# Score and maximum matmuls of an attention and MoE block written as four 32-column tiles

## The chip, the core and the metric

The kernel runs on one core of one Trainium2 chip. Its engines work side by side, each on its own instruction stream, and wait for each other through semaphores: TensorE (PE, matmuls; its weight loads are shown as PEld), VectorE (DVE), ScalarE (ACT), GpSimd (POOL) and the DMA queues issued from SyncE (SP). The metric is the device time of one execution in microseconds.

## The reference

Sixteen sequences of 512 tokens, 128 features. One block adds attention and a mixture of experts, both on the same normalised input:

```
xn = layernorm(x)
attention: 16 heads of 8 features; q, k, v = split(xn @ Wqkv.T + bqkv)
           softmax(q @ k.T / sqrt(8)) @ v, then @ Wo.T + bo
experts:   gate = softmax(xn @ gate_w + gate_b); top 2 of 8
           gelu(gelu(xn @ w1 + b1) @ w2 + b2) @ w3 + b3 of each, weighted
out = x + attention + experts
```

All of it is float32.

## The kernel before

A batch is one sequence; `batches(body)` runs 16 of them on every engine. Before the loop come the layer norm, the projections of the first three batches, the gate, and the maxima of batch 0.

**Scores.** q and k are each split into three bf16 parts, and the products of parts are stacked along the contraction: 9 x 8 = 72 rows (`STACK`), so that one bf16 matmul gives a score at float32 precision. Three further rows of q hold the negative row maximum in three bf16 parts (`SROWS` = 75), so that the score matmul at L891 leaves "score minus maximum" in PSUM, keys on partitions and 512 queries in columns. ScalarE turns it into probabilities (L678, 1024 columns at a time).

**Maxima.** They must be known before. So while batch b is in attention, TensorE also computes the scores of batch b + 1 with queries on partitions (`max_tiles`, L705: 16 heads x 4 chunks = 64 tiles of 128 x 512), into three PSUM banks in turn (two of `psM`, and `psX`), and VectorE reduces each (L955). A tile waits until the reduction of the tile three back is done (`s_mx`). After the 64th, VectorE splits the maxima (`split_max`, L961 to L968), TensorE turns them (`max_turn`, L734), and they reach `qstack` by way of DRAM.

**PV.** `pv_unit` (L717) multiplies the float32 probabilities of four heads by v. Each head's v has 32 columns, and the four matmuls go to column blocks 0, 32, 64 and 96 of the array through `tile_position=(0, 32 * j)`, and to those PSUM partitions of one bank. The trace shows a float32 matmul as two, so a unit has eight.

**Order.** `body` on TensorE runs 16 units of four heads x 128 keys. By hand the order in a unit is: two score matmuls, a maximum tile, two score matmuls, a maximum tile, then PV of the unit before, then the other two or three maximum tiles. The 64 maximum tiles are spread over 15 units (`MAX_UNITS`), four to a unit and five in four of them. A score pair waits for the exponential that read the same half of `psS` a unit earlier (`s_exp`). After the units come the steps of `between`: the turned maxima, the last PV, projections for later batches, output turns (`out0` to `out3`, L758), `att_turn`, `wo` (L766); in batches 4 to 9 these are mixed with twelve slots of expert work (L777, L785, L795, L805). All of those are plain, full-width matmuls. The last batch has no maximum tiles.

Of the kernel before, what the change touches and what calls it, by code (L numbers as in the profile page):

```python
# [21 lines left out]
P = 128  # L22
# [6 lines left out]
STACK = SPLITS * SPLITS * HD  # L29
SROWS = STACK + SPLITS  # L30
# [15 lines left out]
def build_block_kernel(nc, x, wq, wk, wv, wo, bq, bk, bv, bo, gate_w, gate_b, wall, ident, tri, iota, prio, out):  # L46

    with ExitStack() as ctx:
        def sb(name, shape, dt=F32):
            return ctx.enter_context(nc.sbuf_tensor(name, shape, dt))  # L50

        def sem(name):
            return ctx.enter_context(nc.semaphore(name))
# [17 lines left out]
        qstack = [sb(f"qstack{i}", [P, HEADS, SEQ], BF16) for i in range(2)]  # L71
        kstack = [sb(f"kstack{i}", [P, HEADS, SEQ], BF16) for i in range(2)]
# [46 lines left out]
        psS = ctx.enter_context(nc.psum_tensor("psS", [P, 4, 512], F32))  # L119
# [3 lines left out]
        max_banks = [psM[:, 0, :], psM[:, 1, :], psX[:, :]]  # L123
# [40 lines left out]
        s_mxmm, s_mx, s_mp = sem("s_mxmm"), sem("s_mx"), sem("s_mp")  # L164
# [30 lines left out]
        def between(b, moe):  # L195
            if not moe:
                return [(a, None) for a in AUX if (has_qk(b) or a not in ("xq_turn", "q_proj", "k_proj"))
                        and (has_next(b) or a not in ("max_turn", "v_proj"))]
            aux = [(a, None) for a in AUX_MOE]
            steps = aux[0:3] + [("slot_turn", 0), aux[3], ("slot_turn", 1), ("up", 0)] + aux[4:6]  # L200
            aux = aux[6:]
            for t in range(PER):
                steps.append(("mid", t))
                if t + 1 < PER:
                    steps.append(("up", t + 1))
                if t + 2 < PER:
                    steps.append(("slot_turn", t + 2))

                if t == 0 or len(aux) >= PER - t:
                    steps.append(aux.pop(0))  # L210
                steps.append(("down", t))
            return steps + aux
# [12 lines left out]
        def has_next(b):  # L225
            return b + 1 < NB
# [464 lines left out]
        def _(pe):  # L691
            def turn_rows(dst, rows, done):
                for c in range(CH):
                    mm = pe.transpose(dst[:, c * P:(c + 1) * P], rows[:, c, :], ident_s[:, :])
                mm.then_inc(done, 1)

            def max_tiles(g, pair, par, first, last):

                for i in range(first, last):
                    h, c = i // CH, i % CH  # L700
                    if i % (QUAD * CH) == 0:
                        pe.wait_ge(s_stack[par][h // QUAD], 32 * (pair + 1))
                    if i >= 3:
                        pe.wait_ge(s_mx, 4 * HEADS * g + i - 2)
                    pe.matmul(max_banks[i % 3], qstack[par][0:STACK, h, c * P:(c + 1) * P],  # L705
                              kstack[par][0:STACK, h, :], start=True, stop=True).then_inc(s_mxmm, 1)

            def pv_unit(b, par, u):
                q, kc = u // CH, u % CH
                pe.wait_ge(s_exp, 2 * UNITS * b + 2 * u + 2)  # L710
                if kc == 0 and q:
                    pe.wait_ge(s_ot, 4 * b + q)
                if u == 0:
                    pe.wait_ge(s_res, AHEAD + b)
                for j in range(QUAD):
                    h = QUAD * q + j
                    mm = pe.matmul(psV[32 * j:32 * (j + 1), :], v_s[par][:, kc, 9 * h:9 * h + 32],  # L717
                                   probs[:, u % CH, j, :], start=(kc == 0), stop=(kc == CH - 1),
                                   tile_position=(0, 32 * j))
                mm.then_inc(s_pvu, 1)  # L720
                return mm
# [92 lines left out]
            for g in range(3):  # L814
# [7 lines left out]
                if g == 0:  # L822
                    for c in range(CH):
                        mm = pe.matmul(psM[:, 0, c * P:(c + 1) * P], xqT[:, c * P:(c + 1) * P], wv_s[:, :],
                                       start=True, stop=True)
# [33 lines left out]
            for h in range(HEADS):  # L859
                gate(GATES_FIRST + h)  # L860
                max_tiles(0, 0, 0, CH * h, CH * (h + 1))
# [6 lines left out]
            for i, m in enumerate((tri_b, ones_b)):  # L868
                mm = pe.matmul(psM[:, i, :], m, pair_b, start=True, stop=True)
# [4 lines left out]
            def body(b, i, par, moe):  # L874
                pe.wait_ge(s_mrow, 16 * (b + 1))
                tiles = [min(4 * HEADS, 4 * HEADS * u // MAX_UNITS) for u in range(UNITS + 1)]
                for u in range(UNITS):
                    q, kc = u // CH, u % CH
                    cuts = [min(tiles[u] + n, tiles[u + 1]) for n in range(3)] + [tiles[u + 1]]
                    for half in range(2):  # L880
                        if u == 0 and half == 1:

                            if moe:
                                pe.wait_ge(s_y, AHEAD + PER * (b - MOE0))
                            elif b >= MOE1:
                                pe.wait_ge(s_y, AHEAD + ETILES)
                        if u:
                            pe.wait_ge(s_exp, 2 * UNITS * b + 2 * u + half - 1)
                        for j in range(2 * half, 2 * half + 2):
                            h = QUAD * q + j  # L890
                            mm = pe.matmul(psS[:, j, :], kstack[par][0:SROWS, h, kc * P:(kc + 1) * P],  # L891
                                           qstack[par][0:SROWS, h, :], start=True, stop=True)
                        mm.then_inc(s_st, 1)
                        if u == 0 and half == 0:

                            pe.wait_ge(s_v, b + 1)
                            pe.wait_ge(s_qf, min(b + 3, NB))
                            pe.wait_ge(s_kf, min(b + 3, NB))
                        if has_next(b):
                            max_tiles(b + 1, i + (par + 1) // 2, 1 - par, cuts[half], cuts[half + 1])  # L900
                    if u:
                        pv_unit(b, par, u - 1)
                    if has_next(b):
                        max_tiles(b + 1, i + (par + 1) // 2, 1 - par, cuts[2], cuts[3])
                for kind, t in between(b, moe):
                    step(kind, t, b, par, moe)

            batches(body)


# [250 lines left out]
```

## Time and profile before

| | |
|---|---|
| median of 3 runs | 1272.31 us |
| range of the runs | 1268.19 to 1274.86 us |
| profiled execution | 1272.77 us |
| its span, first to last instruction | 1271.0 us |
| mean granted TensorE clock | 0.959 of full |
| PE, DVE, ACT, POOL busy | 92%, 66%, 57%, 40% |

The profile comes from one execution. Busy times of PE overlap, because a matmul is recorded until its result is out while the next already streams: a bf16 matmul of 512 columns has a record of 0.38 us, and its successor starts about 0.22 us after it. Distances between starts are therefore what counts, and a merged row of n matmuls ends with the record of the last. A table of stretches gives, after the stretch and its length, the busy us of PE, PEld, DVE, ACT and POOL in this order, then PE's granted clock, the DMA share and GB/s.

### The profile page before, as it was taken

The numbers are of one execution on the slowest core, as the hardware profiler recorded it, in microseconds if no ns is written. First come the engines' busy times: TensorE is split into PE (matmuls) and PEld (weight loads), VectorE is DVE, ScalarE is ACT, GpSimd is POOL, SyncE is SP. The second block draws the span as 40 slices with busy tenths as digits, with TensorE's granted clock in tenths as the row PEclk, the third lists the DMA queues.
The fourth block names the chain that finished last, engine by engine and source line by source line (L and its number), as shares of the span: only waits on it lengthen the run. The fifth ranks groups of instructions, "written<-read, shape, count | busy, mean of one in ns | idle before, by whom it ended". The sixth has DMA issues, their size and how long they took to land.

```text
span 1271.0 us, 18456 instructions
## 1 busy us (share of the span) xinstructions
PE 1172.3 (92%) x6562; PEld 559.0 (44%) x6562; DVE 836.8 (66%) x1618; ACT 724.2 (57%) x970; POOL 508.8 (40%) x604
## 2 busy tenths in 40 slices
PE   3385999999999999999999999999999999999986
PEld 2131232323326835844843853863862333323321
DVE  4988879787794285276277268258249788797800
ACT  2120567676675475476466466456557667675655
POOL 4613877776512002001000100200218788878751
PEclk9665899999999999999999999999999999999979
DMA  6891236456373573672763663664654536354110
GB/s 249 264 306 46 65 96 192 133 145 192 87 230 105 172 228 83 195 230 57 219 209 80 198 207 80 193 196 113 178 184 115 177 100 199 93 162 107 51 49 9
DMA packets 137195, 190.43 MB, mean 150 GB/s; under 512 B 13536, under 2 KB 107488, under 8 KB 137056
## 3 DMA queue, kind: packets, MB, share of 16 engines
q1 hardware_dynamic: 128912, 172.46, 45.2%
q0 software_dynamic: 8192, 16.79, 4.6%
q8 instruction: 53, 0.87, 0.3%
q14 instruction: 38, 0.31, 0.1%
HBM read 111.87 MB, written 73.92 MB: 146 GB/s over the span
## 4 chain that ended last, share of the span: by engine, by line
PE 82%; DVE 11%; POOL 2%; ACT 2%; DMA 2%; issue 1%; SPq 1%; POOLq 0%; DVEq 0%
PE psV L717 18%; PE psS L891 16%; PE psM L705 12%; PE psS L795 10%; PE psX L705 6%; PE psS L805 5%; PE psS L785 5%; DVE mx L955 4%; DVE xn L948 2%; PE psS L777 1%; PE psS L758 1%; PE psV L766 1%; PE psM L746 1%; ACT probs L678 1%; PE psX L741 1%
## 5 line engine op out<-in xcount | busy, mean ns | idle before, releaser
L678 ACT ACTIVATE probs<-psS 128x1024 f32<-128x1024 f32 x512 | 495.0, 1021 | 212.7 <-PE psS L891 212.7
L955 DVE TENSOR_REDUCE mx<-psM 128x1 f32<-128x512 f32 x688 | 449.9, 684 | 47.5 <-PE psM L705 45.5
L891 PE MATMUL psS<-qstack,kstack 75*128 75x512 bf16 x1024 | 307.7, 386 | 10.0 <-DMA qstack<-max_rows 8.8
L717 PE MATMUL psV<-probs,v_s 128*32 128x512 f32 x2048 | 277.2, 613 | 0.6 <-ACT probs L678 0.6
L705 PE MATMUL psM<-kstack,qstack 72*128 72x512 bf16 x688 | 256.6, 396 | 10.0 <-DVE mx L955 9.7
L955 DVE TENSOR_REDUCE mx<-psX 128x1 f32<-128x512 f32 x336 | 229.6, 683 | 18.7 <-PE psX L705 17.8
L632 ACT ACTIVATE h<-psS,w_e 128x256 f32<-128x256 f32 x288 | 120.9, 471 | 153.0 <-PE psS L795 151.4
L891 PEld LDWEIGHTS psS<-qstack,kstack 75*128 75x128 bf16 x1024 | 97.9, 99 | 138.4 <-ACT probs L678 24.6
L705 PEld LDWEIGHTS psM<-kstack,qstack 72*128 72x128 bf16 x688 | 60.9, 97 | 218.3 <-DVE mx L955 170.0
L519 POOL DMA_INDIRECT w_e<-slot_outs,slots x128 | 121.9, 952 | 80.7 <-ACT probs L678 47.2
L1001 DVE COPY xT<-psS 128x256 f32<-128x256 f32 x72 | 30.6, 425 | 166.8 <-PE psS L777 166.8
L509 POOL DMA_INDIRECT slot_rows<-xn,slots x128 | 123.0, 961 | 38.7 <-issue 33.7
L795 PE MATMUL psS<-h,w_e 128*128 128x256 f32 x576 | 136.2, 379 | 0.0
L705 PE MATMUL psX<-kstack,qstack 72*128 72x512 bf16 x336 | 132.3, 394 | 3.2 <-DVE mx L955 3.0
L546 POOL TENSOR_TENSOR xres<-xres,bo_s 128x512 f32<-128x512 f32 x16 | 20.5, 1282 | 268.0 <-DMA xres<-in_x 267.9
L438 POOL TENSOR_SCALAR parts<-qk_f 128x512 bf16<-128x512 f32 x28 | 17.3, 618 | 260.6 <-issue 242.8
L795 PEld LDWEIGHTS psS<-h,w_e 128*128 128x128 f32 x576 | 104.2, 190 | 14.2 <-ACT h L632 3.0
L717 PEld LDWEIGHTS psV<-probs,v_s 128*32 128x32 f32 x2048 | 40.7, 109 | 100.8 <-issue 96.8
L805 PE MATMUL psS<-w_e,h 128*128 128x128 f32 x576 | 80.2, 282 | 0.2
L785 PE MATMUL psS<-xT,w_e 128*128 128x256 f32 x288 | 73.9, 379 | 0.0
L705 PEld LDWEIGHTS psX<-kstack,qstack 72*128 72x128 bf16 x336 | 32.7, 97 | 92.4 <-DVE mx L955 73.1
L805 PEld LDWEIGHTS psS<-w_e,h 128*128 128x128 f32 x576 | 69.8, 191 | 4.4 <-ACT h L632 1.4
(149 smaller groups left out, 878.4 us busy)
## 6 DMA issues: line engine op xcount, KB each, us to landing
w_e<-in_wall SPq DMA_DIRECT2D x72, 578.0 KB, 4.0
stack_rows<-parts SPq DMA_DIRECT2D x84, 384.0 KB
qstack<-stack_rows SPq DMA_DIRECT2D x64, 288.0 KB
kstack<-stack_rows SPq DMA_DIRECT2D x64, 288.0 KB
slot_rows<-h SPq DMA_DIRECT2D x18, 512.0 KB, 9.4
xs<-slot_rows SPq DMA_DIRECT2D x72, 128.0 KB, 3.8
slot_outs<-ys SPq DMA_DIRECT2D x72, 128.0 KB, 3.8
stack_rows<-probs SPq DMA_DIRECT2D x12, 384.0 KB
```

Source lines behind the costliest of these rows:

```text
L509: pool.indirect_dma_start(out=xs_d, out_offset=bass.IndirectOffsetOnAxis(ap=slots[:, k, t:t + 1], axis=0), in_=xn[:, t, :], in_offset=None ...
L519: pool.indirect_dma_start(out=gathered[g % 2][:, CH * k + c, :], out_offset=None, in_=ys_d, in_offset=bass.IndirectOffsetOnAxis(ap=slots[: ...
L632: act.activation(dst[:, c, :], psS[:, bank, c * SLOT:(c + 1) * SLOT], ACT.Gelu, bias=w_e[t % WBUFS][:, at + c:at + c + 1]).then_inc(done, 1)
L678: act.activation(probs[:, u % CH, 2 * half:2 * half + 2, :], psS[:, 2 * half:2 * half + 2, :], ACT.Exp, scale=SCALE).then_inc(s_exp, 1)
L705: pe.matmul(max_banks[i % 3], qstack[par][0:STACK, h, c * P:(c + 1) * P], kstack[par][0:STACK, h, :], start=True, stop=True).then_inc(s_mx ...
L717: mm = pe.matmul(psV[32 * j:32 * (j + 1), :], v_s[par][:, kc, 9 * h:9 * h + 32], probs[:, u % CH, j, :], start=(kc == 0), stop=(kc == CH - 1),
L785: mm = pe.matmul(psS[:, 0, c * SLOT:(c + 1) * SLOT], w[:, c * P:(c + 1) * P], xT[t % 2][:, :], start=True, stop=True)
L795: mm = pe.matmul(psS[:, 1, c * SLOT:(c + 1) * SLOT], w[:, at:at + P], h1[:, k, :], start=(k == 0), stop=(k == 1))
L805: mm = pe.matmul(psS[:, 3, c * P:(c + 1) * P], h2[:, k, c * P:(c + 1) * P], w[:, at:at + D], start=(k == 0), stop=(k == 1))
L891: mm = pe.matmul(psS[:, j, :], kstack[par][0:SROWS, h, kc * P:(kc + 1) * P], qstack[par][0:SROWS, h, :], start=True, stop=True)
L955: dve.reduce_max(mx[:, c, h:h + 1], max_banks[(CH * h + c) % 3], AX.X).then_inc(s_mx, 1)
L1001: dve.tensor_copy(xT[t % 2][:, :], psS[:, 2, 0:SLOT]).then_inc(s_xT, 1)
```

## The change

Each score matmul and each maximum matmul, so far one instruction with 128 weight columns, is written as four with 32 weight columns each, at the column blocks 0, 32, 64 and 96, into the same bank's partitions. All four read the same moving operand of 512 columns. Only the fourth increments the semaphore. PV and all other matmuls stay.

```diff
+            def quarters(dst, lhsT, rhs):
+
+                for n in range(4):
+                    mm = pe.matmul(dst[32 * n:32 * (n + 1), :], lhsT[:, 32 * n:32 * (n + 1)], rhs,
+                                   start=True, stop=True, tile_position=(0, 32 * n))
+                return mm
...
-                    pe.matmul(max_banks[i % 3], qstack[par][0:STACK, h, c * P:(c + 1) * P],
-                              kstack[par][0:STACK, h, :], start=True, stop=True).then_inc(s_mxmm, 1)
+                    quarters(max_banks[i % 3], qstack[par][0:STACK, h, c * P:(c + 1) * P],
+                             kstack[par][0:STACK, h, :]).then_inc(s_mxmm, 1)
...
-                            mm = pe.matmul(psS[:, j, :], kstack[par][0:SROWS, h, kc * P:(kc + 1) * P],
-                                           qstack[par][0:SROWS, h, :], start=True, stop=True)
+                            mm = quarters(psS[:, j, :], kstack[par][0:SROWS, h, kc * P:(kc + 1) * P],
+                                          qstack[par][0:SROWS, h, :])
```

No instruction of another engine moves. On TensorE, at the seam from the last steps of a MoE batch (`down` L805, `wo` L766) to the scores of the next, before:

```order
L766 MATMUL psV<-wo_s,attT 128x128 x4
L805 MATMUL psS<-w_e,h 128x128 x4
L891 MATMUL psS<-qstack,kstack 128x512 x2
L705 MATMUL psM<-kstack,qstack 128x512
L891 MATMUL psS<-qstack,kstack 128x512 x2
```

and of the changed kernel, where L700 is the matmul in `quarters`, and `wo` and `down` stand at L773 and L812:

```order
L773 MATMUL psV<-wo_s,attT 128x128 x4
L812 MATMUL psS<-w_e,h 128x128 x4
L700 MATMUL psS<-qstack,kstack 32x512 x8
L700 MATMUL psM<-kstack,qstack 32x512 x4
L700 MATMUL psS<-qstack,kstack 32x512 x8
```

The change of shape from 128 wide to 32 wide now stands between `down` and the first score.

On TensorE in the middle of a batch, from one PV to the next, before:

```order
L717 MATMUL psV<-probs,v_s 32x512 x4
L705 MATMUL psM<-kstack,qstack 128x512 x2
L891 MATMUL psS<-qstack,kstack 128x512 x2
L705 MATMUL psX<-kstack,qstack 128x512
L891 MATMUL psS<-qstack,kstack 128x512 x2
L705 MATMUL psM<-kstack,qstack 128x512
L717 MATMUL psV<-probs,v_s 32x512 x4
```

and of the changed kernel, with PV at L724:

```order
L724 MATMUL psV<-probs,v_s 32x512 x4
L700 MATMUL psM<-kstack,qstack 32x512 x8
L700 MATMUL psS<-qstack,kstack 32x512 x8
L700 MATMUL psX<-kstack,qstack 32x512 x4
L700 MATMUL psS<-qstack,kstack 32x512 x8
L700 MATMUL psM<-kstack,qstack 32x512 x4
L724 MATMUL psV<-probs,v_s 32x512 x4
```

The order is the same; every row between two PVs has four times as many instructions, and all of them have PV's shape.

On TensorE at the end of a batch, from the last maximum tiles to the first step behind the last PV, before:

```order
L705 MATMUL psM<-kstack,qstack 128x512
L891 MATMUL psS<-qstack,kstack 128x512 x4
L717 MATMUL psV<-probs,v_s 32x512 x4
L734 MATMUL psX<-ident_b,mparts 48x128 x4
L717 MATMUL psV<-probs,v_s 32x512 x4
L694 MATMUL psX<-ident_s,xq_rows 128x128 x4
```

and of the changed kernel:

```order
L700 MATMUL psM<-kstack,qstack 32x512 x4
L700 MATMUL psS<-qstack,kstack 32x512 x16
L724 MATMUL psV<-probs,v_s 32x512 x4
L741 MATMUL psX<-ident_b,mparts 48x128 x4
L724 MATMUL psV<-probs,v_s 32x512 x4
L694 MATMUL psX<-ident_s,xq_rows 128x128 x4
```

The turned maxima and the last PV keep their forms and neighbours; only what stands ahead of the last but one PV is in quarters.

## Rows read from the trace of the kernel before

**Rows 1.** The page: busy us and share of the span; chain that ended last.
```profile
PE 1172.3 (92%) x6562; PEld 559.0 (44%) x6562; DVE 836.8 (66%) x1618; ACT 724.2 (57%) x970; POOL 508.8 (40%) x604
...
PE psV L717 18%; PE psS L891 16%; PE psM L705 12%; PE psS L795 10%; PE psX L705 6%; PE psS L805 5%; PE psS L785 5%; DVE mx L955 4%; DVE xn L948 2%; PE psS L777 1%; PE psS L758 1%; PE psV L766 1%; PE psM L746 1%; ACT probs L678 1%; PE psX L741 1%
```

**Rows 2.** The page, groups: count | busy us, mean ns | idle before, what ended it.
```profile
L678 ACT ACTIVATE probs<-psS 128x1024 f32<-128x1024 f32 x512 | 495.0, 1021 | 212.7 <-PE psS L891 212.7
L955 DVE TENSOR_REDUCE mx<-psM 128x1 f32<-128x512 f32 x688 | 449.9, 684 | 47.5 <-PE psM L705 45.5
L891 PE MATMUL psS<-qstack,kstack 75*128 75x512 bf16 x1024 | 307.7, 386 | 10.0 <-DMA qstack<-max_rows 8.8
L717 PE MATMUL psV<-probs,v_s 128*32 128x512 f32 x2048 | 277.2, 613 | 0.6 <-ACT probs L678 0.6
```

**Rows 3.** Timeline of PE, batch 10: start us, length us, engine, line, operation.
```profile
948.27 1.07 PE L717 MATMUL psV<-probs,v_s 128*32 128x512 f32 x8
...
950.80 0.38 PE L705 MATMUL psM<-kstack,qstack 72*128 72x512 bf16 x1
951.11 1.07 PE L717 MATMUL psV<-probs,v_s 128*32 128x512 f32 x8
952.11 0.39 PE L705 MATMUL psX<-kstack,qstack 72*128 72x512 bf16 x1
...
953.28 0.39 PE L705 MATMUL psX<-kstack,qstack 72*128 72x512 bf16 x1
...
954.26 1.07 PE L717 MATMUL psV<-probs,v_s 128*32 128x512 f32 x8
```

**Rows 4.** Timeline of weight loads and reductions, the same stretch.
```profile
950.15 0.32 PEld L891 LDWEIGHTS psS<-qstack,kstack 75*128 75x128 bf16 x2
...
950.90 1.28 DVE L955 TENSOR_REDUCE mx<-psM 128x1 f32<-128x512 f32 x2
951.11 0.16 PEld L717 LDWEIGHTS psV<-probs,v_s 128*32 128x32 f32 x8 [0.43 <-issue]
...
952.54 0.69 DVE L955 TENSOR_REDUCE mx<-psX 128x1 f32<-128x512 f32 x1 [0.35 <-PE psX L705]
```

**Rows 5.** Timeline of PE, end of batch 11, then the first scores of batch 12.
```profile
1048.61 1.02 PE L741 MATMUL psX<-xqT,wk_s 128*128 128x512 f32 x2
1049.47 1.15 PE L766 MATMUL psV<-wo_s,attT 128*128 128x128 f32 x8
1050.46 0.60 PE L891 MATMUL psS<-qstack,kstack 75*128 75x512 bf16 x2
```

**Rows 6.** Timeline of all engines, end of batch 10's units.
```profile
983.24 1.07 PE L717 MATMUL psV<-probs,v_s 128*32 128x512 f32 x8
...
987.45 0.23 DVE L968 TENSOR_TENSOR mparts<-mr,mparts 128x64 bf16<-128x64 f32 x1
...
987.79 0.24 PEld L734 LDWEIGHTS psX<-ident_b,mparts 128*48 128x48 bf16 x4 [1.77 <-issue]
...
988.13 0.16 PEld L717 LDWEIGHTS psV<-probs,v_s 128*32 128x32 f32 x8
...
989.13 0.42 PEld L694 LDWEIGHTS psX<-ident_s,xq_rows 128*128 128x128 f32 x4 [0.84 <-issue]
```

**Rows 7.** Timeline of PE and ACT, start of batch 10.
```profile
942.06 0.60 PE L891 MATMUL psS<-qstack,kstack 75*128 75x512 bf16 x2
...
942.69 3.77 ACT L678 ACTIVATE probs<-psS 128x1024 f32<-128x1024 f32 x4 [0.38 <-PE psS L891]
...
944.68 0.60 PE L891 MATMUL psS<-qstack,kstack 75*128 75x512 bf16 x2
...
945.44 0.64 PE L717 MATMUL psV<-probs,v_s 128*32 128x512 f32 x4
```

**Rows 8.** Stretch, length, busy us (x count) by engine, clock, DMA; prologue, last batch.
```profile
75.00:117.00 42.00, 31.14 (x67) 6.64 (x66) 39.65 (x75) 3.26 (x5) 9.87 (x10) 0.54 0.54 193
...
1232.00:1255.00 23.00, 21.93 (x133) 4.36 (x136) 0.00 (x0) 21.48 (x24) 0.00 (x0) 1.00 0.00 1
```

## Prediction

> **What bounds the kernel now.** I read the page first: TensorE (PE) is busy 92% of the span, VectorE (DVE) 66%, ScalarE (ACT) 57%, and of the chain that ended last 18% lies on PV matmuls (L717), 16% on scores (L891) and 12 and 6% on the maxima (L705) [rows 1]. So PE sets the pace, and this change touches 2048 of its matmuls: 1024 scores and 1024 maxima. The groups by line give the other two engines that could take over: an exponential of 1021 ns (two per unit) and a maximum reduction of 684 ns (four or five per unit) [rows 2].
>
> Then the timeline of one stretch of attention, which repeats in every batch. A unit with four maximum tiles lasts 2.84 us from PV start to PV start, one with five 3.15 us [rows 3]. From the last plain matmul to PV it is 0.31 us (950.80 to 951.11), and from the PV start to the next plain matmul 1.00 us. The seven steps between plain bf16 matmuls share the rest, 2.84 - 0.31 - 1.00 = 1.53: 0.218 each; the first one behind PV is a little longer, so I take 0.217 (two records of 0.38 fill 0.60 [rows 5]). Both seams of PV hold a loss of tile switching:
> - Entry: 0.31 - 0.217 = 0.093 us.
> - Exit: eight weight loads of 0.109 start within 0.16 us [rows 4], so quarters start (0.16 - 0.109)/7 = 7 ns apart. The eight matmuls take 1.07 us [rows 3] and the last record 0.59 as that of any late fp32 pass (the mean of both passes is 613 ns [rows 2]), so pass two starts 1.07 - 0.59 - 0.02 = 0.455 us after pass one. A plain fp32 pass of 512 columns streams in 1.02 - 0.59 = 0.43 us [rows 5], so pass two starts when the last quarter of pass one has streamed (3 x 7 ns later than the first). By the same rule the PV would end its streaming at 2 x 0.454 = 0.908 us; the next matmul comes at 1.00. Loss: 0.092 us.
> The loss is the tile's, not the type's: from plain fp32 (wo, L766) to plain bf16 scores, the last of eight records starts at 1049.47 + 1.15 - 0.28 = 1050.34 and the first score at 1050.46, 0.12 later, its usual step of 0.11 [rows 5]. Plain fp32 behind PV waits 1.00 too (988.13 to 989.13) [rows 6]. What is lost is the load of the weights: next to each other, plain loads start with the matmul before them (950.15), at a switch the load starts only when its own matmul does, after 0.43 to 0.84 us without a load [rows 4, 6].
>
> **What the change removes.** In the attention loop score, maximum and PV matmuls all become 128x32 column tiles. 0.093 + 0.092 = 0.185 us per PV unit goes, where PE is what the next step waits for. One entry of 0.09 us comes in per batch, from plain wo or down to the first scores; the last PV of a batch keeps plain matmuls on both sides.
>
> **What it adds.** Each of the 2048 matmuls becomes four loads of 32 columns and four matmuls, each over the same 512 columns. If they run side by side as PV's quarters do, a group costs one bf16 stream plus the three staggers: 0.217 + 3 x 0.007 = 0.238 us instead of 0.217. bf16 quarters aren't in this trace, so this is bounded: below by no stagger at all, 0.217; above, (a) by the fp32 stream of the same shape, 0.43 + 0.02 = 0.45; (b) by a load that isn't hidden, 0.238 + 0.09 = 0.33; (c) by issue, below. I take 0.238, by the row nearest to it: four PV quarters of 512 fp32 columns stream in 0.43 us, what one plain fp32 pass takes, so four streams at once cost nothing, and an fp32 stream carries the same bytes per ns as a bf16 stream in 0.217.
> The Trainium skill ("TensorE: Matmul & The Clock Gate", Part 3) gives about 4 ns per tile in place of the 7 here; the PV rows disagree with it, and by it the sum would be that of the second rival.
>
> Issue: a unit of eight groups now has 80 PE instructions (8 x 8, and 16 for PV) instead of 32, in 2.8 us: 35 ns for each is all there is. Behind the wait for the maxima's split PE started 4 loads and 4 matmuls at 987.79 and all eight loads of PV by 988.29 - 0.11 = 988.18, 23 instructions in program order, 0.50 us after the wait ended (987.45 + 0.23) [rows 6]: 22 ns each, if none was queued ahead of that wait (L731, with the step of `settle` behind it). The densest long stretch, fp32 wo at one pair per 0.112 us [rows 5], only says at most 56 ns.
>
> **The sum, for one batch with a successor.**
> - Start, first score to first PV, 14 groups: 3.38 us now, 942.06 to 945.44. The second pair of the second unit (944.68) waits for the second exponential, which ends about 942.69 + 0.91 + 1.03 = 944.63 [rows 7]. After: entry 0.09 and the first pair's staggers (0.04) push that wait to about +0.13, and three groups follow (0.71 for 0.76 with PV's old entry): 3.46. **+0.08.**
> - Ten units with four maxima: 8 x 0.238 + 0.908 = 2.81 for 2.84. **-0.28.**
> - Three with five: 9 x 0.238 + 0.908 = 3.05 for 3.15. Now 0.08 of it is a wait for a free bank: the fifth step behind 952.11 (three maxima, two scores: 5 x 0.217 = 1.09) comes at 953.28, 1.17 later, for the reduction of that bank's last tile ends at 952.54 + 0.69 = 953.23 [rows 3, 4]. After the change that reduction is about 0.09 - 0.02 = 0.07 earlier and the matmul without the wait 0.09 - 5 x 0.021 = 0.01 later than 953.20: no wait is left. **-0.30.**
> - Tail: from the PV at 983.24 to the turned maxima at 987.82 the way goes by DVE, three reductions 0.60 apart and four small operations [rows 4, 6]; only PV's exit is on it. **-0.09.** The slower score groups behind it are hidden there.
> Together -0.59, times 15 is -8.9 us. The first batch's maxima (L705, 64 tiles ahead of the loop) are hidden: DVE is busy 39.65 of 42 us there, PE's clock stands at half [rows 8], and 64 groups of twice 0.22 us are 28 us. In the last batch, without maxima, ACT is busy 21.48 of 23 us [rows 8], so of 0.185 - 4 x 0.02 = 0.10 per unit little comes through: -0.5. MoE steps, projections and turns aren't touched.
> Sum -9.4 on a profiled 1272.77 us (span 1271.0): 1263.4. The median of the runs shown is 0.46 lower: **1263 us**, -0.7%.
> A group counts about 121 times per batch on PE's way (14 + 80 + 27), some 1815 in all: each ns of its true cost is 1.8 us of the end. The forecast is the difference of two nearly equal sums, 256 x 0.185 = 47 us of switches against 1815 x 0.021 = 38 us of staggers; its sign hangs on 5 ns.
>
> **Rivals.**
> - *No difference.* A group costs 0.240 to 0.246: 1815 x 0.002 to 0.008 = +4 to +15 on the forecast, 1267 to 1278. For it: any small price of loading four times. 0.16.
> - *Smaller stagger.* Where bf16 quarters start about half as far apart as the PV rows show, 4 ns: group 0.229, PV 0.890; units 2.72 and, held by DVE's banks, 2.98: ten times -0.12, three times -0.17, tail -0.11, start +0.05 is -1.8 per batch, 1245. Against: 7 ns in every PV. 0.07.
> - *The load isn't hidden (slower).* Each group would start as after a switch: 0.33. 1815 x 0.09 = +163: about 1425. It decides as soon as the next group's loads can't start before its own matmuls. Against: PV's second four loads start within 0.16 us, under the running first pass. 0.08. The Trainium skill ("TensorE: Matmul & The Clock Gate", Part 3) says that weight loads overlap running matmuls only where the row group differs; all quarters here share their rows, so by that rule this rival would be the outcome. Neither PV nor the plain loads at 950.15 follow it [rows 4].
> - *Issue binds (slower).* PE's sequencer can't keep 35 ns per instruction. At 40 ns a unit is 3.2 us (+0.39, 195 units, +76: about 1340), at 45 ns +0.8 (1415), at the 56 ns bound +1.7 (1590). The point is 35 ns; for it speaks only that no long stretch here is denser than 56, against it the 22 ns. It would also show if fetching two thirds more instructions stalls. 0.13.
> - *Quarters don't stream side by side in bf16 (slower).* Group 0.45: +0.21 x 1815 = +380, 1645. 0.04.
> The other 0.52 is the forecast, with 1255 to 1267 around it.
>
> **How the numbers follow.** About 0.5% (6 us) is what a measurement of this kernel can tell from no change. Faster: nearly all of 0.52, the 0.07, and little of "no difference": 0.55. Same: 0.17. Slower: 0.28. The range from 1245 holds forecast, small stagger and no difference (0.75) and to reach eight in ten takes in the mild end of the issue case, 40 ns and the like, near 1340; I set 1335.
>
> **What would show it.** Quarter groups: the start of one group to the next, 0.238; if 0.22 no stagger, if 0.33 with the loads late, the load rival; if single quarters of one group start 50 ns or more apart, issue. PV must start 0.24 after the last group's start, and the next group 0.91 after PV's. Units 2.81 and 3.05, turned maxima 4.49 after the last but one PV. DVE idle before reductions falls a little, ACT stays. Wrong at once would be a clock below full in the attention loop, or loads of 32 columns that run one after another.

## Result and profile after

| | before | after |
|---|---|---|
| median | 1273.59 us (4 runs, 1268.19 to 1281.84) | 1237.26 us (4 runs, 1235.63 to 1238.96) |
| profiled execution / its span | 1272.77 / 1271.0 us | 1235.63 / 1233.8 us |
| PE matmuls (and as many weight loads) | 6562 | 12706 |

Ratio of the fast runs 0.9733, 95% interval 0.9691 to 0.9776 (the quotient of the two medians in the table is 0.9715); timed again on another occasion, 0.9763 (0.9730 to 0.9797). The time lies below the forecast's range, which began at 1245 us. The forecast had the sign and a quarter of the size: -9.4 us in its sum, -37 between the two profiled spans. Some 10 of these 37 us do not come from the change, as the last batch and the start of the loop show below; the two ratios say 30 to 34 us.

The page of the changed kernel, busy times and groups (they answer to [rows 1, 2]; L700 is the matmul in `quarters`, L724 PV):

```profile
PE 1117.4 (91%) x12706; PEld 610.3 (49%) x12706; DVE 836.3 (68%) x1618; ACT 719.8 (58%) x970; POOL 509.3 (41%) x604
...
L700 PE MATMUL psS<-qstack,kstack 75*32 75x512 bf16 x4096 | 312.0, 384 | 18.6 <-DMA qstack<-max_rows 16.7
...
L724 PE MATMUL psV<-probs,v_s 128*32 128x512 f32 x2048 | 268.6, 600 | 0.6 <-ACT probs L678 0.6
```

PE is still the bound. A PV matmul has become shorter (613 to 600 ns on average) without being touched, and one wait has grown: that for the maxima on their way through DRAM, from 8.8 [rows 2] to 16.7 us.

The timeline of PE in batch 10 (answers to [rows 3]), a unit with four maxima and one with five:

```profile
928.15 1.03 PE L724 MATMUL psV<-probs,v_s 128*32 128x512 f32 x8
...
930.53 0.39 PE L700 MATMUL psM<-kstack,qstack 72*32 72x512 bf16 x4
930.75 1.03 PE L724 MATMUL psV<-probs,v_s 128*32 128x512 f32 x8
931.61 0.39 PE L700 MATMUL psM<-kstack,qstack 72*32 72x512 bf16 x4
931.83 0.39 PE L700 MATMUL psX<-kstack,qstack 72*32 72x512 bf16 x4
...
932.25 0.61 PE L700 MATMUL psS<-qstack,kstack 75*32 75x512 bf16 x8
932.79 0.40 PE L700 MATMUL psM<-kstack,qstack 72*32 72x512 bf16 x4
...
933.68 1.03 PE L724 MATMUL psV<-probs,v_s 128*32 128x512 f32 x8
```

- A group of four quarters starts 0.22 us after the one before (931.61 to 931.83): **no more than a plain matmul**, not 0.238.
- Last group to PV is 0.22 us (930.53 to 930.75) instead of 0.31, PV to the next group 0.86 instead of 1.00. The unit has 2.60 us (928.15 to 930.75) instead of 2.84: -0.24, all of it at the two seams (0.09 + 0.14).
- The unit with five maxima has 2.93 instead of 3.15. The wait for a bank, which the prediction had dissolved, is still there: 932.79 comes 0.54 behind two groups that take 0.43.

And its weight loads (answers to [rows 4]):

```profile
930.31 0.11 PEld L700 LDWEIGHTS psM<-kstack,qstack 72*32 72x32 bf16 x4
930.53 0.34 PEld L724 LDWEIGHTS psV<-probs,v_s 128*32 128x32 f32 x8
931.18 0.11 PEld L700 LDWEIGHTS psM<-kstack,qstack 72*32 72x32 bf16 x4 [0.31 <-issue]
```

PV's first loads now start with the group ahead of PV (930.53 against 930.75), and the next group's with PV's second pass (931.18 against 931.61). Before, both started together with their own matmul.

**From there to the total.** In batch 5 the stretch from the first score to the first PV went from 3.38 to 3.32 us, that from the last but two PV to the turned maxima from 4.44 to 4.32. With ten units at -0.24 and three at -0.22 that is 0.06 + 2.40 + 0.66 + 0.12 = 3.2 us, and the period of an expert batch indeed fell from 99.1 to 96.0 us, of a plain one (batch 2) from 53.55 to 50.44. Fifteen times 3.1 would be 47 us. What is missing is given back in three places, and in each of them PE waits for something else.

- Batches 0 and 1 together took 115.4 us and take 114.4 (-1 instead of -6). In batch 1 PE waits 2.90 us for a reduction where it waited 1.09, and 1.4 us behind that wait the granted clock is at half for 3.4 us.
- Batches 10 to 13 together took 215.2 us and take 210.1 (-5 instead of -12). In 10, 12 and 13 a small VectorE operation on the way of the maxima is late (its rows are in the last section), PE waits 2.2 to 2.5 us for it, and the granted clock falls to half for 3.4 us at the end of the wait or up to 1.6 us behind it. These three take 53.1 us each, batch 11 takes 50.7. The stretch in batch 10 (the columns are those of [rows 8]; the clock is the 0.50):

```profile
956.80:960.20 3.40, 3.40 (x18) 3.09 (x17) 1.16 (x5) 1.02 (x2) 2.26 (x3) 0.50 0.44 110
```

- Batch 14 took 56.6 and takes 61.2 (+5 instead of -3). Here the wait is seen in PE, GpSimd (POOL) and SyncE's queue (SPq) of the changed kernel:

```profile
1164.03 0.38 PE L741 MATMUL psX<-ident_b,mparts 128*48 128x128 bf16 x4 [0.91 <-DVE mparts L975]
...
1175.37 1.26 POOL L542 TENSOR_TENSOR w_e<-w_e 128x512 f32<-128x512 f32 x1
...
1176.66 0.33 SPq L417 DMA_DIRECT2D out<-w_e  x1
1177.04 0.43 SPq L321 DMA_DIRECT2D max_rows<-mT  x1
...
1182.84 1.47 PE L700 MATMUL psS<-qstack,kstack 75*32 75x512 bf16 x12 [11.41 <-DMA qstack<-max_rows]
```

TensorE has turned the maxima by 1164.4, but their store (L321) is queued behind the store of an output (L417), and that waits for GpSimd's combine (L542). PE idles 11.4 us. In the kernel before it was 2.96:

```profile
1213.89 1.04 PE L891 MATMUL psS<-qstack,kstack 75*128 75x512 bf16 x4 [2.96 <-DMA qstack<-max_rows]
```

**What is not the change.** The last batch itself went from 57.1 to 51.0 us. That is the clock: in the profile of before it was granted at its half level (1.2 GHz) for 17.1 us of this batch, and in the changed kernel 7.6 us of a half-clock stretch of 13.7 lie in the wait ahead of it. Two kernels of experiment 5 have neither the wait nor the long half-clock stretch, and their last batches are equally long, with plain matmuls and with quarters. The stretch at half clock before, and the last batch of the plain and of the changed kernel of experiment 5:

```profile
1215.00:1232.10 17.10, 16.49 (x52) 2.80 (x52) 0.00 (x0) 10.43 (x12) 11.41 (x17) 0.50 0.13 39
```
```profile
1212.70:1263.10 50.40, 36.92 (x222) 9.70 (x219) 3.30 (x10) 33.11 (x37) 17.91 (x28) 0.94 0.08 26
```
```profile
1174.20:1224.60 50.40, 34.81 (x413) 12.02 (x412) 3.30 (x10) 32.63 (x37) 24.78 (x36) 0.94 0.11 35
```

The remaining 4 us lie ahead of the loop, where the first score came at 124.5 us in the profile of before and at 118.5 to 121.8 in all the others, whatever their matmuls. The whole account is -1.0 (batches 0, 1), -6.1 (2, 3), -19.1 (4 to 9), -5.1 (10 to 13), +4.6 (14), -6.1 (last batch) and -4.4 (ahead of the loop), together -37.2 us.

### The profile page after: what moved, and what is told of

Same layout as the page of the kernel before. It is cut to its first block, busy times and chain, and to the rows that moved or that the text cites. A ratio compares the mean times of both kernels' runs of the same rounds, so it can differ in the third digit from the quotient of the medians.

```text
span 1233.8 us, 30744 instructions
## 1 busy us (share of the span) xinstructions
PE 1117.4 (91%) x12706; PEld 610.3 (49%) x12706; DVE 836.3 (68%) x1618; ACT 719.8 (58%) x970; POOL 509.3 (41%) x604
## 4 chain that ended last, share of the span: by engine, by line
PE 78%; DVE 11%; POOL 3%; ACT 2%; DMA 2%; issue 2%; SPq 1%; POOLq 0%; DVEq 0%
PE psS L700 16%; PE psV L724 16%; PE psM L700 11%; PE psS L802 10%; PE psS L812 6%; PE psX L700 5%; PE psS L792 5%; DVE mx L962 5%; DVE xn L955 2%; ACT probs L678 2%; PE psS L784 1%; PE psS L765 1%; PE psV L773 1%; POOL w_e L519 1%; PE psM L753 1%
## 5 line engine op out<-in xcount | busy, mean ns | idle before, releaser
L700 PE MATMUL psS<-qstack,kstack 75*32 75x512 bf16 x4096 | 312.0, 384 | 18.6 <-DMA qstack<-max_rows 16.7
L700 PE MATMUL psM<-kstack,qstack 72*32 72x512 bf16 x2752 | 260.3, 391 | 13.8 <-DVE mx L962 13.6
L724 PE MATMUL psV<-probs,v_s 128*32 128x512 f32 x2048 | 268.6, 600 | 0.6 <-ACT probs L678 0.6
L700 PEld LDWEIGHTS psS<-qstack,kstack 75*32 75x32 bf16 x4096 | 106.0, 97 | 128.5 <-ACT probs L678 20.6
L700 PEld LDWEIGHTS psM<-kstack,qstack 72*32 72x32 bf16 x2752 | 72.9, 95 | 193.9 <-DVE mx L962 133.6
L700 PE MATMUL psX<-kstack,qstack 72*32 72x512 bf16 x1344 | 134.7, 391 | 3.6 <-DVE mx L962 3.6
L724 PEld LDWEIGHTS psV<-probs,v_s 128*32 128x32 f32 x2048 | 60.8, 111 | 49.5 <-issue 2.4
L812 PE MATMUL psS<-w_e,h 128*128 128x128 f32 x576 | 80.3, 282 | 0.2
L700 PEld LDWEIGHTS psX<-kstack,qstack 72*32 72x32 bf16 x1344 | 35.6, 96 | 84.8 <-DVE mx L962 49.8
L812 PEld LDWEIGHTS psS<-w_e,h 128*128 128x128 f32 x576 | 69.8, 191 | 4.5 <-ACT h L632 1.4
```

Source lines behind the costliest of these rows:

```text
L700: mm = pe.matmul(dst[32 * n:32 * (n + 1), :], lhsT[:, 32 * n:32 * (n + 1)], rhs, start=True, stop=True, tile_position=(0, 32 * n))
L812: mm = pe.matmul(psS[:, 3, c * P:(c + 1) * P], h2[:, k, c * P:(c + 1) * P], w[:, at:at + D], start=(k == 0), stop=(k == 1))
```

## Experiments

A total that stands here without a ratio is of one execution, and four executions of the kernel before lay between 1268.19 and 1281.84 us. The distances inside a unit repeat to about 0.01 us from batch to batch, so the argument rests on them.

**1. Whose gain is it: the seams' or the quarters'?** Three kernels that keep the seams or add some: six in a unit, four, and two as before. Scores in quarters, maxima plain:

```diff
-                    quarters(max_banks[i % 3], qstack[par][0:STACK, h, c * P:(c + 1) * P],
-                             kstack[par][0:STACK, h, :]).then_inc(s_mxmm, 1)
+                    pe.matmul(max_banks[i % 3], qstack[par][0:STACK, h, c * P:(c + 1) * P],
+                              kstack[par][0:STACK, h, :], start=True, stop=True).then_inc(s_mxmm, 1)
```

> Only the score matmuls are quarters, the maximum matmuls are plain again. A unit then has six changes of tile shape where the kernel before has two and the changed kernel none. Theory (each change of tile shape costs about 0.12 us, a quarter group costs what a plain matmul costs): unit with four maxima 2.84 + 4 x 0.12 = 3.32 us, total about 1272 + 0.48 x 210 = 1370 us. Rival (the gain lies in the quarters themselves, being started or loaded in smaller pieces): half of the gain, about 1255 us. My prediction's prices (0.09 per change, 0.021 per group): 2.84 + 4 x 0.09 + 4 x 0.02 = 3.28.

1380.2 us. The timeline of its PE:

```profile
1053.56 1.07 PE L724 MATMUL psV<-probs,v_s 128*32 128x512 f32 x8
1054.56 0.61 PE L712 MATMUL psM<-kstack,qstack 72*128 72x512 bf16 x2
...
1055.64 0.39 PE L712 MATMUL psX<-kstack,qstack 72*128 72x512 bf16 x1
1055.96 0.62 PE L700 MATMUL psS<-qstack,kstack 75*32 75x512 bf16 x8
...
1056.83 1.07 PE L724 MATMUL psV<-probs,v_s 128*32 128x512 f32 x8
```

3.27 us: a seam stands in each of the six changes, for instance 0.32 from a plain matmul to a quarter group (1055.64 to 1055.96). (3.27 - 2.60)/6 = 0.11 per seam. The total came near the expected 1370 partly by luck: in batch 0 the granted clock stayed at half until 215.6 us, and this batch took 103.1 us instead of 60.7.

Maxima in quarters, scores plain:

```diff
-                            mm = quarters(psS[:, j, :], kstack[par][0:SROWS, h, kc * P:(kc + 1) * P],
-                                          qstack[par][0:SROWS, h, :])
+                            mm = pe.matmul(psS[:, j, :], kstack[par][0:SROWS, h, kc * P:(kc + 1) * P],
+                                           qstack[par][0:SROWS, h, :], start=True, stop=True)
```

> Only the maximum matmuls are quarters, the scores are plain. PV, two maxima, two scores, maximum, two scores, maximum, PV: four changes of tile shape in a unit. Theory: 2.84 + 2 x 0.12 = 3.08 us, total about 1272 + 0.24 x 210 = 1322 us. Rival (gain in the quarters themselves): about 1255 us.

1294.5 us, lower than the 1322 of the theory. An expert batch grew by 2.5 us only (99.1 to 101.6), as the units with five maxima went from 3.15 to 3.24, and the last batch (50.4 us for 57.1) and the start of the loop (118.5 for 124.5) hide 13 us more. The unit with four is near the expected 3.08: 3.03 us (976.86 to 979.89 in its timeline), (3.03 - 2.60)/4 = 0.11 per seam.

```profile
976.86 1.03 PE L724 MATMUL psV<-probs,v_s 128*32 128x512 f32 x8
977.72 0.39 PE L700 MATMUL psX<-kstack,qstack 72*32 72x512 bf16 x4
...
979.66 0.40 PE L700 MATMUL psX<-kstack,qstack 72*32 72x512 bf16 x4
979.89 1.03 PE L724 MATMUL psV<-probs,v_s 128*32 128x512 f32 x8
```

Where PV has quarters on both sides its seams are gone, though plain scores stand two steps away.

Both in halves, two tiles of 64 columns:

```diff
-                for n in range(4):
-                    mm = pe.matmul(dst[32 * n:32 * (n + 1), :], lhsT[:, 32 * n:32 * (n + 1)], rhs,
-                                   start=True, stop=True, tile_position=(0, 32 * n))
+                for n in range(2):
+                    mm = pe.matmul(dst[64 * n:64 * (n + 1), :], lhsT[:, 64 * n:64 * (n + 1)], rhs,
+                                   start=True, stop=True, tile_position=(0, 64 * n))
```

> Scores and maxima as two matmuls of 64 columns each at column blocks 0 and 64, PV as it is with 32. If only the same tile shape as PV's spares the change, the two changes per unit stay: 2.84 us and about 1272 us in all. If any column tiling is enough, 2.60 us and about 1237 us. Rival (gain in the quarters themselves): between, about 1255 us.

1271.0 us. Its timeline:

```profile
962.11 0.38 PE L700 MATMUL psX<-kstack,qstack 72*64 72x512 bf16 x2
962.42 1.07 PE L724 MATMUL psV<-probs,v_s 128*32 128x512 f32 x8
963.42 0.62 PE L700 MATMUL psM<-kstack,qstack 72*64 72x512 bf16 x4
...
965.27 1.06 PE L724 MATMUL psV<-probs,v_s 128*32 128x512 f32 x8
```

0.31 into PV, 1.00 out of it, 2.85 us a unit: as before the change. So it isn't that tiles are small, nor that there are several, but that they have the width of PV's. The rival "gain in the quarters themselves" has fallen in all three. The Trainium skill ("TensorEngine Tiling (Array Packing)", Tiling Modes) says that changing the tiling mode, not just the tile, drains TensorE; the seams agree, with 0.11 to 0.12 us each. Whether that time is the drain itself or the load that comes late with it, no run separates.

**2. Was there ever a stagger to pay?** The prediction read 0.455 us between PV's two passes as 0.43 of streaming and 0.021 of stagger. PV computed twice, in the kernel before and in the changed one, adds two more passes without a seam:

```diff
-                for j in range(QUAD):
-                    h = QUAD * q + j
+                for again in range(2):
+                    for j in range(QUAD):
+                        h = QUAD * q + j
...
-                                   probs[:, u % CH, j, :], start=(kc == 0), stop=(kc == CH - 1),
-                                   tile_position=(0, 32 * j))
+                                       probs[:, u % CH, j, :], start=(kc == 0 and again == 0),
+                                       stop=(kc == CH - 1 and again == 1), tile_position=(0, 32 * j))
```

> The kernel before with every PV unit computed twice into the same sums (the output stays the same, since numerator and denominator both double). Four passes of quarters in a row instead of two, no further change of tile shape. Theory (what the prediction took for a stagger between pass one and two belongs to the change of shape): passes two to four start 0.43 us after each other, the unit grows by 2 x 0.432 = 0.864 to 3.70 us. Prediction's reading (each quad adds its 0.021 stagger): all passes 0.454 apart, unit 2.84 + 0.908 = 3.75 us. Total about 1272 + 0.87 x 240 = 1480 us.

> The changed kernel with every PV unit computed twice. Theory: no pass has a stagger of its own, unit 2.60 + 0.864 = 3.46 us, 0.24 below the plain kernel with PV twice; total about 1237 + 0.86 x 240 = 1443 us or a little more. Stagger reading: 2.60 + 0.908 = 3.51 us.

1462.5 and 1412.0 us. PE's timeline in the plain kernel with PV twice:

```profile
1081.71 1.93 PE L718 MATMUL psV<-probs,v_s 128*32 128x512 f32 x16
1083.57 0.39 PE L705 MATMUL psM<-kstack,qstack 72*128 72x512 bf16 x1
...
1085.40 1.92 PE L718 MATMUL psV<-probs,v_s 128*32 128x512 f32 x16
```

and in the changed kernel with PV twice:

```profile
1052.51 1.89 PE L725 MATMUL psV<-probs,v_s 128*32 128x512 f32 x16
1054.23 0.39 PE L700 MATMUL psX<-kstack,qstack 72*32 72x512 bf16 x4
...
1055.97 1.89 PE L725 MATMUL psV<-probs,v_s 128*32 128x512 f32 x16
```

Units of 3.69 and 3.46 us, each 0.86 above its kernel with PV once, not 0.91. PV's way out is 1.86 in the one and 1.72 in the other: four passes of 0.43 are 1.72, so the changed kernel has nothing beside the streams. In the plain kernel the fourth pass starts 1.93 - 0.59 - 0.02 = 1.32 behind the first, which is 0.455 + 2 x 0.43; only the **first** pass behind a seam takes longer. So the 0.02 that was put down as each group's stagger was a third piece of the seam: entry 0.09, 0.02 inside, and the rest of the 0.24 at the exit.

**3. Does the order of the quarters matter?** I took the missing stagger to be handed on: each block is free again in the order in which it was filled. Turning the order of every second group should then cost it each time.

```diff
-                for n in range(4):
+                turn[0] += 1
+                for n in (range(4) if turn[0] % 2 else range(3, -1, -1)):
```

> The changed kernel, but every second group issues its quarters in the order 3, 2, 1, 0. Theory (each quarter waits only for its own column block, so in the same order the stagger of a group is handed on and never added up): with the order turned round the block that started last is wanted first, and each group then adds its stagger, 10 to 20 ns: unit with four maxima 2.60 + 8 x 0.01 to 0.02 = 2.68 to 2.76 us, total about 1237 + 0.08 to 0.16 x 210 = 1254 to 1271 us. Rival (a group starts as a whole, whatever the order): 2.60 us and 1237 us.

1238.2 us, unit 2.59 us:

```profile
929.95 1.04 PE L726 MATMUL psV<-probs,v_s 128*32 128x512 f32 x8
...
932.54 1.04 PE L726 MATMUL psV<-probs,v_s 128*32 128x512 f32 x8
```

That explanation falls. A group doesn't pay a stagger, in whatever order; **why** not stays open.

**4. How near is PE to its issue bound?** The issue rival had a chance of 0.13 and didn't come. How far away it was: each quarter cut into two matmuls of 256 columns.

```diff
-                for n in range(4):
-                    mm = pe.matmul(dst[32 * n:32 * (n + 1), :], lhsT[:, 32 * n:32 * (n + 1)], rhs,
-                                   start=True, stop=True, tile_position=(0, 32 * n))
+                for c in range(2):
+                    for n in range(4):
+                        mm = pe.matmul(dst[32 * n:32 * (n + 1), 256 * c:256 * (c + 1)], lhsT[:, 32 * n:32 * (n + 1)],
+                                       rhs[:, 256 * c:256 * (c + 1)], start=True, stop=True,
+                                       tile_position=(0, 32 * n))
```

> Each quarter is cut again into two matmuls of 256 of the 512 moving columns, so a group has 8 loads and 8 matmuls and a unit with four maxima 144 PE instructions, 18 ns for each in 2.6 us. Theory: if PE can issue that fast the unit stays near 2.60 (plus some ns per matmul, 2.65) and the total at about 1245 us. Issue rival: at 22 ns per instruction, the rate read behind the wait in the trace of before, the unit becomes 3.2 us and the total about 1237 + 0.6 x 210 = 1360 us; at 35 ns 5.0 us and 1740 us.

1271.1 us. Neither outcome: most units still last 2.62 us, which for 144 instructions is 18 ns each, sustained, but there are stretches without loads in between. From its waits, its DMA queues and its timeline of loads:

```profile
PEld psM L701 <- issue: 92.6, 260, 4.6
```
```profile
q8 instruction: 165, 2.70, 0.9%
```
```profile
870.22 0.14 PEld L701 LDWEIGHTS psM<-kstack,qstack 72*32 72x32 bf16 x7 [4.63 <-issue]
```

(the columns of a wait: us in total, times, longest; of a queue: packets, MB, share). In this stall PE stops for 4.6 us in the middle of a group, waiting for no engine and no buffer. The queue that fetches instructions moves 165 packets of 16 KB where the changed kernel moves 101: 64 more for 16384 more instructions, 256 to a packet. In the clean units one packet lasts 256 x 18 ns = 4.7 us, in the changed kernel 256 x 2.60/80 = 8.3 us. The larger stalls end 2.3 to 3.0 us behind the start of such a packet, and where two fall close together they are 256 instructions apart, give or take two, so fetching is the likely cause; taking the fetch away wasn't tried. The changed kernel shows no such stall in its units.

**5. The gain given back.** SyncE's queue sends the maxima ahead of the store that waits for GpSimd, with changed and with plain matmuls:

```diff
                     for q in range(HEADS // QUAD):
+                        if q == HEADS // QUAD - 1:
+                            write_max(b + 1, 1 - par)
+                            read_max(b + 1, 1 - par)
                         for g in stored(b, q):
                             store_out(g)
-                    write_max(b + 1, 1 - par)
-                    read_max(b + 1, 1 - par)
```

(the same in the other branch of `body`, for earlier batches).

> The changed kernel, but SyncE's queue sends the turned maxima out and back before the store of the fourth quarter of each batch's units (which waits for GpSimd's combine). Theory (8 us of the gain were given back where the last batch waits 11.4 us for the maxima, that stood behind a store waiting for GpSimd): the wait falls to 3 us or less, total 1229 us. Rival (the wait is the DMA's own time or GpSimd's indirect transfers filling the rings): no change, 1237 us.

> The kernel before with the same reordering of SyncE's queue. There the last batch waits 2.96 us for the maxima. Theory: at most 1 to 2 us less, 1271 us, as GpSimd's combine was done in time; the gap to the changed kernel with the reordering then is 42 us instead of 36. Rival (the reordering itself is what helps, whatever the matmuls): 8 us less, 1264 us.

1228.2 us with quarters, ratio 0.9683 (0.9644 to 0.9722); 1269.3 us with plain matmuls, ratio 1.0003 (0.9978 to 1.0028). SyncE's queue and PE of the former:

```profile
1167.74 0.34 SPq L321 DMA_DIRECT2D max_rows<-mT  x1
...
1176.43 0.36 SPq L418 DMA_DIRECT2D out<-w_e  x1
```
```profile
1173.12 1.16 PE L774 MATMUL psV<-wo_s,attT 128*128 128x128 f32 x8 [0.69 <-ACT attT L626]
1174.21 1.05 PE L701 MATMUL psS<-qstack,kstack 75*32 75x512 bf16 x16
```

The scores of the last batch follow `wo` at once. About 9 us that GpSimd and the order of a queue had taken are back (the span goes from 1233.8 to 1224.6 us, batch 14 from 61.2 to 52.9). In the plain kernel, which had waited only 2.96 us there, the same edit changes nothing that the runs can tell. Side by side the matmuls' shape is then worth 41 us.

**6. The bank wait in units with five maxima.** On top of it, the fifth tile goes ahead of PV:

```diff
-                    cuts = [min(tiles[u] + n, tiles[u + 1]) for n in range(3)] + [tiles[u + 1]]
+                    extra = tiles[u + 1] - tiles[u] > QUAD
+                    cuts = [min(tiles[u] + n, tiles[u + 1]) for n in (0, 1, 2 + extra)] + [tiles[u + 1]]
```

The changed kernel was timed again beside it:

> The changed kernel once more, timed on the same chip as the next run: 1237 us, ratio 0.973.

> The kernel with the maxima sent first in SyncE's queue, and in the four units with five maximum tiles the fifth is issued ahead of PV instead of behind it (two, not three, behind PV). Theory: those units last 2.93 us where PE's work is 9 x 0.217 + 0.864 = 2.82, as three tiles in a row behind PV outrun VectorE's 0.60 per reduction and the next waits for a free bank; spread they last 2.82 to 2.85 us. 15 batches x 3.5 units x 0.1 = 5 us: 1228 - 5 = 1223 us. Rival (VectorE's rate, not the order, sets these units): 2.93 us, 1228 us.

1240.0 us (ratio 0.9763) and 1223.4 us, ratio 0.9634 (0.9601 to 0.9667). PE of the latter:

```profile
913.74 1.03 PE L725 MATMUL psV<-probs,v_s 128*32 128x512 f32 x8
...
916.12 0.39 PE L701 MATMUL psM<-kstack,qstack 72*32 72x512 bf16 x4
916.38 0.40 PE L701 MATMUL psX<-kstack,qstack 72*32 72x512 bf16 x4
916.61 1.03 PE L725 MATMUL psV<-probs,v_s 128*32 128x512 f32 x8
```

2.87 instead of 2.93: half of what was expected there (0.04 is still waited for at 916.38), and the third of the long units has 2.95 to 2.97, no gain. So the total of 1223 was met by another way than the expected one. The tile that the last units share has only moved (2.60 and 2.37 became 2.88 and 2.16), and up to the last unit a batch gains 0.03 us. What it gains lies behind it: the maxima are turned earlier, 42.1 us behind the first score instead of 42.4 in batches 4 to 9, and the period of an expert batch falls from 96.0 to 95.7; fifteen times that would be the 5 us. In single batches the profiles differ by more than this (batch 1: 55.4 us with the maxima first, 51.2 here), so the 5 us aren't traced further. This is the fastest version of the study, 47 us below its runs of the kernel before (1270.22).

## Why the prediction was wrong

By its own steps:

- **Seams.** "0.093 + 0.092 = 0.185 us per PV unit goes": right in kind, short in size. Measured 0.24. The missing part (0.055 us) is the 0.02 inside PV that was booked as stagger, and its consequence at the exit: measured from the start of the second pass, PV's exit had 1.00 - 0.455 = 0.545, not 0.454, and goes to 0.43.
- **The group, the step that failed.** "0.217 + 3 x 0.007 = 0.238 us instead of 0.217": measured 0.217. One reading, 0.455 between two passes, was taken for a rule of every group, although both passes stood right behind a seam, the only place in that loop where column tiles ever start. The bound "below by no stagger at all" was the true value; it was listed, but only halfway to it was given a chance. 1815 x 0.021 = 38 us had been charged for it, and the seams were 256 x 0.05 = 13 us short. On the period of a batch both show as -3.1 instead of -0.59 us, 15 x 2.5 = 38 us in all, since some of these groups stand in front of waits for VectorE and ScalarE.
- **The bank wait.** "No wait is left" in the units with five maxima: 0.11 is left, since PE speeds up by more than assumed while three reductions stay 0.60 apart. It takes back 0.11 us in each of the three units.
- **Start and tail.** +0.08 forecast, -0.06 measured: again the group's price. -0.09 forecast, -0.12 measured in an undisturbed batch: the exit's size (0.14 for 0.09). The PV from which the tail is counted (983.24 before) is the last but two; "What would show it" calls it the last but one.
- **What is late next.** Not looked at: the end of the program. The prediction said that other engines keep up, and in the units they do; but SyncE's queue and GpSimd have their own pace in batches 10 to 15, and the store that holds up the maxima took 9 us back. The wait of 2.96 us was there to be read in the profile of before. VectorE's late operations in batches 10, 12 and 13 took some 7 us more.
- **Rivals.** The load that isn't hidden and the quarters that don't stream side by side did not come: loads start one group ahead (930.31 and 930.53 above), under running matmuls of the same rows. The rule of the Trainium skill ("TensorE: Matmul & The Clock Gate", Part 3) that they overlap only where the row group differs is not followed by this trace. The 4 ns per tile of the same section are what the quarters of the changed kernel show: four loads of 0.097 start within 0.11 us, (0.11 - 0.097)/3. What neither the rival nor I had is that they aren't added up. Issue did not bind; experiment 4 shows where it begins.
- **The last batch.** -0.5 forecast, -6 measured between the two profiles. That is the clock: where the clock is alike the last batch takes 50.4 us with either shape.

## What to carry to other kernels

If matmuls of two tile shapes alternate on TensorE, count the changes: each cost 0.11 to 0.12 us here, and in the traces no weights were loaded ahead across one. Writing the wide matmul in the narrow one's shape removed it at no price per group, with four times the instructions. A duration that is read right behind a stall belongs to the stall until a second one, away from it, says the same. And when a bound engine gets 3% faster, look for waits of a few us that are already there at the end of the program, in the order of a queue: they grow by what is gained. Look also at the clock behind such a wait: here it was at half for 3.4 us around the end, or up to 1.6 us behind it, of waits of 2.2 to 2.9 us.

## What was not expected of the hardware

- Four bf16 matmuls of 32 x 512 at four column blocks, reading the same operand, take the same 0.217 us as one of 128 x 512, loads included, and in either order of the blocks.
- A change between a column tile of 64 and one of 32 costs as much as one between a plain matmul and a tile (2.85 us a unit).
- PE takes an instruction every 18 ns over whole units, and then stands still for up to 4.6 us, probably for its next 256 instructions.
- A small VectorE operation can last six to nine times as long beside GpSimd. Of the four operations that split the maxima, one took 1.29 us in batch 10 (L973) and 1.82 us in batch 12 (L968), where 0.20 is usual for both, and each ended 0.05 to 0.06 us after a GpSimd tensor operation that ran beside it:

```profile
953.46 1.26 POOL L542 TENSOR_TENSOR w_e<-w_e 128x512 f32<-128x512 f32 x1
953.49 1.29 DVE L973 CAST mparts<-mr 128x64 bf16<-128x64 f32 x1
```
```profile
1056.65 1.82 DVE L968 TENSOR_SCALAR mparts<-mx 128x64 bf16<-128x64 f32 x1
1057.13 1.27 POOL L546 TENSOR_TENSOR xres<-xres,bo_s 128x512 f32<-128x512 f32 x1
```

  Batch 13 of this profile has the same (1.29 us), and so has batch 11 of the kernel before (1.17 us for 0.22, beside L539): the change only moved the maxima to where the two engines meet more often. It repeats in each of the profiles of the changed kernel and in those of experiments 5 and 6, but no run keeps the two engines apart, so that the one holds up the other is a reading and not tested.
